# Stage seams, returned rows and set-up in a twelve-stage fp32 network kernel

### What does this kernel compute?

```python
x = x + diff_attention(layernorm(x))          # 8 heads, two maps each
x = x + sparse_ffn_gelu(layernorm(x))         # 8 experts, top 2, and a shared expert
x = x + causal_attention(layernorm(x))        # 16 heads of 8
x = x + sparse_ffn_gelu(layernorm(x))
x = x + single_head_attention(layernorm(x))
x = x + swiglu_layer(layernorm(x))            # attention, then 8 experts, top 2, and a shared one
x = x + recurrence_layer(layernorm(x))        # gated linear scan, then a gated mlp
x = x + swiglu_layer(layernorm(x))
```

### What was edited?

The clearing of a stage's semaphores moves from its close, where an all-engine barrier followed it, to the opening of the next block, and that barrier goes; one clearing and barrier stay at the end of the program. The set-up of attention transposes the first batch before the weights are in place and writes the constant parts of V and O behind them. The last four or five row sends of an attention stage move to the start of the expert stage, and in the full attentions the addition to X moves ahead of the last root. The expert stage transposes its first three batches in a row and computes the router's logits before the shared expert's first batch. ScalarE fetches and weighs the second returned row of each token; VectorE weighs the first and adds eight weighed tiles at once. The last expert stage stores the output by quarters in place of a separate stage.

```diff
 class Stage:
+    def block(self):
+        if Stage.closed:
+            self.nc.clear_and_free_semaphores(Stage.closed)
+        Stage.closed = []
+        return self.nc.Block()
     def close(self):
-        self.nc.clear_and_free_semaphores(self.sems)
-        self.nc.all_engine_barrier()
+        Stage.closed = self.sems
         self.ctx.close()
...
 def sparse_expert_stage(nc, tag, kind, G, w):
+    def fetch_results(eng, c, q):
+        src = YBUF[c * NTOK + q * NTOK // 4:c * NTOK + (q + 1) * NTOK // 4, :].rearrange("(t p) d -> p t d", p=P)
+        eng.dma_start(xs[c][:, q * 8:(q + 1) * 8, 0:D], src).then_inc(returned[q], 16)
...
         def _(sp):
-                for c in range(2):
-                    src = YBUF[c * NTOK + q * NTOK // 4:c * NTOK + (q + 1) * NTOK // 4, :].rearrange("(t p) d -> p t d", p=P)
-                    sp.dma_start(xs[c][:, q * 8:(q + 1) * 8, 0:D], src).then_inc(returned[q], 16)
+                fetch_results(sp, 0, q)
...
+            if "out" in w:
+                for q in range(4):
+                    sp.wait_ge(w_step, W_STEPS + 2 * q + 2)
+                    sp.dma_start(w["out"][q * NTOK // 4:(q + 1) * NTOK // 4, :].rearrange("(t p) d -> p t d", p=P), X[:, PAD + q * 8:PAD + (q + 1) * 8, :]).then_inc(stored, 16)
+                sp.wait_ge(stored, 64)
...
         def _(pool):
+            for n in range(EARLY * 2 * TPB - w["left"], EARLY * 2 * TPB):
+                send_rows(pool, G, n // 2, n % 2, sent)
...
         def _(act):
-            turned(0)
+            for n in range(3):
+                turned(n)
             shared(0)
-            turned(1)
-            turned(2)
...
+            for r in range(RING):
+                act.wait_ge(back[r], NBACK * ((NTILE + RING - 1 - r) // RING))
+            act.wait_ge(sh_added, NBLK * SHADD)
+            for q in range(4):
+                fetch_results(act, 1, q)
+            act.wait_ge(w_step, W_STEPS)
+            for q in range(4):
+                act.wait_ge(returned[q], 32)
+                for t in range(q * 8, (q + 1) * 8):
+                    last = act.activation(xs[1][:, t, 0:D], xs[1][:, t, 0:D], ACT.Identity, scale=W1_[:, t:t + 1])
+                last.then_inc(scaled, 1)
...
         def _(dve):
             norm_late()
             dve.wait_ge(consts_in, NCONST)
-            shared_part(0)
             dve.wait_ge(lg_psum, 1)
...
-            shared_part(1)
+            shared_part(0)
             dve.wait_ge(pos_psum, 1)
...
+            shared_part(1)
             shared_part(2)
...
-                for c, wc in enumerate((W0, W1_)):
-                    for t in range(q * 8, (q + 1) * 8):
-                        last = dve.scalar_tensor_tensor(X[:, PAD + t, :], xs[c][:, t, 0:D], wc[:, t:t + 1], X[:, PAD + t, :], ALU.mult, ALU.add)
-                    ch(last)
+                for t in range(q * 8, (q + 1) * 8):
+                    last = dve.scalar_tensor_tensor(X[:, PAD + t, :], xs[0][:, t, 0:D], W0[:, t:t + 1], X[:, PAD + t, :], ALU.mult, ALU.add)
+                ch(last)
+                dve.wait_ge(scaled, q + 1)
+                part = X[:, PAD + q * 8:PAD + (q + 1) * 8, :]
+                ch(dve.tensor_tensor(part, part, xs[1][:, q * 8:(q + 1) * 8, 0:D], ALU.add))
...
         def _(pe):
             turn(0)
-            pe.wait_ge(consts_in, NCONST)
-            shared_first(0)
             turn(1)
             turn(2)
+            pe.wait_ge(consts_in, NCONST)
             logits()
+            shared_first(0)
             shared_first(1)
+            places()
             shared_second(0)
             shared_first(2)
-            places()
...
 def attention_stage(nc, tag, kind, G, w):
         def _(pool):
-            while sends < EARLY * 2 * TPB:
-                send(sends)
-                sends += 1
             if diff:
                 head_root(NSEQ)
             next_root(NSEQ)
-            next_root(NSEQ + 1)
             if full:
                 pool.wait_ge(misc_read, NEND + 2)
                 pool.tensor_tensor(XS[:, NSEQ + S0 - 1, :, :], XS[:, NSEQ + S0 - 1, :, :], YS[:, NSEQ + S0 - 1, :, :], ALU.add)
+            next_root(NSEQ + 1)
...
         def _(act):
-            act.wait_ge(started, 1)
+            act.wait_ge(w_in, NWIN)
             x_turned(lead["T"], lead_bank["T"])
+            act.wait_ge(started, 1)
...
         def _(pe):
-            pe.wait_ge(started, 1)
             turn(0, lead["T"], lead_bank["T"])
+            pe.wait_ge(started, 1)
             project(lead["QK0"], 0, lead_bank["QK0"], lead["T"])
...
             pe.wait_ge(p_set, 1)
+            pe.wait_ge(o_set, 1)
```

More of the change, by code:

```diff
@@ L50 @@
 class Stage:
+    closed = []
     def __init__(self, nc):
@@ L243, in sparse_expert_stage @@
     outb, xtb, misc, posb = [st.bank(f"{tag}_{n}") for n in ("out", "xt", "misc", "pos")]
-    sh_out = [outb, posb]
+    sh_out, turn_bank = [outb, posb], [xtb, posb, misc, xtb]
     LATE = range(EARLY * TPB, NTT)
@@ L263, in sparse_expert_stage @@
     LAST = NTILE - 1
+    W_STEPS = 5 if gelu else 6
+    stored, scaled = sem("stored"), sem("scaled")
+    def fetch_results(eng, c, q):
+        src = YBUF[c * NTOK + q * NTOK // 4:c * NTOK + (q + 1) * NTOK // 4, :].rearrange("(t p) d -> p t d", p=P)
+        eng.dma_start(xs[c][:, q * 8:(q + 1) * 8, 0:D], src).then_inc(returned[q], 16)
     SHADD = 3 if gelu else 1
-    with nc.Block() as block:
+    with st.block() as block:
         @block.sync
@@ L332, in turned @@
                 act.wait_ge(xT_psum, n + 1)
-                act.activation(xT[n % 3][:, :], (misc if n == 2 else xtb)[:, :], ACT.Identity, scale=1.0 if gelu else nw[:, :]).then_inc(xT_ready, 1)
+                act.activation(xT[n % 3][:, :], turn_bank[min(n, 3)][:, :], ACT.Identity, scale=1.0 if gelu else nw[:, :]).then_inc(xT_ready, 1)
             def shared(n):
@@ L554, in _ @@
                 dve.wait_ge(returned[q], 32)
-                for c, wc in enumerate((W0, W1_)):
-                    for t in range(q * 8, (q + 1) * 8):
-                        last = dve.scalar_tensor_tensor(X[:, PAD + t, :], xs[c][:, t, 0:D], wc[:, t:t + 1], X[:, PAD + t, :], ALU.mult, ALU.add)
-                    ch(last)
+                for t in range(q * 8, (q + 1) * 8):
[4 more added lines that the diff above has]
+                ch(dve.tensor_tensor(part, part, xs[1][:, q * 8:(q + 1) * 8, 0:D], ALU.add))
+            assert ch.n == W_STEPS + 8
         @block.tensor
@@ L565, in turn @@
                     pe.wait_ge(xn_ready, 1)
-                if n > 0 and n != 2:
+                if n > 2:
                     pe.wait_ge(xT_ready, n)
-                bank = misc if n == 2 else xtb
+                bank = turn_bank[min(n, 3)]
                 for t in range(TPB):
@@ L734, in _ @@
             pool.iota(C["slot"][:, :], [[P, TILE // P]], base=0, channel_multiplier=1, **small)
[L735 to L745, removed]
     st.close()
@@ L827, in attention_stage @@
     ot_read, ob_full, mt_full, mt_read = sem("ot_read"), sem("ob_full"), sem("mt_full"), sem("mt_read")
+    v_step = sem("v_step")
     o_set, p_set, p_masked = sem("o_set"), sem("p_set"), sem("p_masked")
@@ L1000, in _ @@
                     pool.tensor_tensor(XS[:, b + S0 - 1, :, :], XS[:, b + S0 - 1, :, :], YS[:, b + S0 - 1, :, :], ALU.add)
-            while sends < EARLY * 2 * TPB:
-                send(sends)
-                sends += 1
+            assert sends == EARLY * 2 * TPB - w["left"]
             if diff:
@@ L1151, in _ @@
             for n in range(2):
[L1152 to L1155, removed]
+                last = dve.memset(wqk[n][:, :], 0.0)
+            last.then_inc(w_step, 1)
             norm(0)
@@ L1158, in _ @@
                 norm2(0)
[L1159 to L1163, removed]
             dve.wait_ge(c_pool, 2)
             dve.reduce_sum(colc[:, :], rows[:, :], AX)
-            if masked:
-                dve.tensor_copy(identb[:, :], ident[:, :])
-                dve.tensor_copy(maskS[:, :, :], mf[:, 0:2, :])
+            dve.wait_ge(w_step, 1)
             dve.wait_ge(w_in, NWIN)
@@ L1177, in _ @@
                 dve.memset(credit[:, 13:14], 0.0).then_inc(started, 1)
-            dve.wait_ge(started, 1)
+            if masked:
+                dve.tensor_copy(identb[:, :], ident[:, :])
+                dve.tensor_copy(maskS[:, :, :], mf[:, 0:2, :])
+            for k in range(2):
+                dve.memset(V[k][:, :, :, DV:VG], 0.0)
+            dve.memset(V[1][:, :, :, 0:DV], 0.0).then_inc(v_step, 1)
+            dve.memset(O[:, :, :, :], 1.0)
+            dve.wait_ge(v_step, 1)
+            for k in range(2):
+                last = dve.memset(V[k][:, :, :, DV:OV], 1.0)
+            last.then_inc(o_set, 1)
             if diff:
+                dve.wait_ge(started, 1)
                 dve.reduce_sum(lams[:, :], lamp[:, :, :].rearrange("p a (h d) -> p (a h) d", d=DH), AX).then_inc(w_step, 1)
@@ L2267, in network @@
```

(19 more changed lines are left out.)

### What does the profiler show before the change?

How to read it: one execution, slowest core, us unless ns; L and a number is a source line. 1 busy time by engine, 2 the same in 40 slices (tenths; PEclk the granted TensorE clock), 3 DMA queues, 4 the chain that set the end, 5 groups by cost and what they waited for, 6 DMA issues and landing times. The chain is left out here.

```text
span 2873.2 us, 70415 instructions
## 1 busy us (share of the span) xinstructions
PE 2482.2 (86%) x22636; PEld 1799.0 (63%) x22636; DVE 1818.2 (63%) x5297; ACT 1498.6 (52%) x3132; POOL 1200.3 (42%) x1908
## 2 busy tenths in 40 slices
PE   5999997996899998994899998894676799998894
PEld 3666664796677775993666665594233466665594
DVE  4677674545567774445677776566676577776565
ACT  3555553474465663673466665242364266665242
POOL 3556664553345554451222334363212222334363
PEclk9999998998999998997899999897777999999897
DMA  2000002123000003222000000223000000000234
GB/s 55 1 6 11 11 11 77 45 71 98 5 5 13 13 15 93 61 72 63 4 2 9 12 12 17 78 83 100 6 0 5 4 2 9 12 12 17 77 85 124
DMA packets 132217, 100.15 MB, mean 35 GB/s; under 512 B 23111, under 2 KB 119893, under 8 KB 131984
## 3 DMA queue, kind: packets, MB, share of 16 engines
q1 hardware_dynamic: 113680, 60.34, 8.0%
q0 software_dynamic: 18304, 36.88, 3.8%
HBM read 58.22 MB, written 40.76 MB: 34 GB/s over the span
## 5 line engine op out<-in xcount | busy, mean ns | idle before, releaser
L1043 ACT ACTIVATE A_Pm<-A_t 128x768 f32<-128x768 f32 (+1 forms) x512 | 469.7, 917 | 322.8 <-PE A_t L1392 319.6
L1384 PE MATMUL A_s<-A_K,A_Q 32*128 32x256 f32 (+1 forms) x4224 | 545.0, 375 | 12.0 <-DVE A_padm L1196 7.5
L1392 PE MATMUL A_t<-A_Q,A_K 32*128 32x256 f32 (+1 forms) x4096 | 526.8, 374 | 0.0
L1196 DVE TENSOR_REDUCE A_padm<-A_s 128x4 f32<-128x1024 f32 x264 | 323.7, 1226 | 163.9 <-PE A_s L1384 160.3
L1384 PEld LDWEIGHTS A_s<-A_K,A_Q 32*128 32x128 f32 x4224 | 322.0, 185 | 150.7 <-issue 69.8
L320 POOL DMA_INDIRECT ybuf<-F_yo,F_idx x284 | 297.7, 1048 | 251.2 <-DVE F_yo L508 144.5
L1392 PEld LDWEIGHTS A_t<-A_Q,A_K 32*128 32x128 f32 x4096 | 349.8, 184 | 6.2
L972 POOL TENSOR_SCALAR_AFFINE_SELECT A_Pm<-A_Pm 128x256 f32<-128x256 f32 x512 | 214.6, 442 | 315.7 <-ACT A_Pm L1043 314.9
L185 POOL DMA_INDIRECT xbuf<-xs,dst x256 | 265.9, 1039 | 175.3 <-DVE dst L181 115.2
L641 PE MATMUL F_hb<-F_xT,F_wt 128*128 128x128 f32 x2272 | 306.6, 278 | 2.5 <-DVE F_wt L518 1.2
L1419 PE MATMUL A_ot<-A_Pm,A_V 128*32 128x256 f32 (+3 forms) x3640 | 293.9, 387 | 11.8 <-POOL A_Pm L972 11.7
(11 more groups left out here) (396 smaller groups left out, 4655.8 us busy)
## 6 DMA issues: line engine op xcount, KB each, us to landing
F_xr<-xbuf SPq DMA_DIRECT2D x284, 68.0 KB
xs<-ybuf SPq DMA_DIRECT2D x32, 512.0 KB, 6.9
ybuf<-F_yo,F_idx POOLq DMA_INDIRECT x284
xbuf<-xs,dst POOLq DMA_INDIRECT x256, 2.3
F_WA<-in_L_ffn_ew SPq DMA_DIRECT2D x2, 2048.0 KB, 9.4
F_WA<-in_L_ffn_ew SPq DMA_DIRECT2D x16, 256.0 KB, 5.1
F_WA<-in_L_ffn_e_gate SPq DMA_DIRECT2D x2, 1024.0 KB, 5.7
F_WA<-in_L_ffn_e_up SPq DMA_DIRECT2D x2, 1024.0 KB, 8.0
```

Source lines behind the costliest of these rows:

```text
L1043: act.activation(Pm[r][:, j:j + 2, :], tbank[:, :].rearrange("p (j k) -> p j k", j=2)[:, :, 0:PW], ACT.Exp, scale=SCALE).then_inc(t_free, 1)
L1196: last = dve.reduce_max(padm[r][:, :, 2 * h:2 * h + 2, DH].rearrange("p t j -> p j t"), sbank[:, :].rearrange("p (j t k) -> p j t k", j=2, ...
L1384: last = pe.matmul(sbank[:, k * 512 + o:k * 512 + o + nk], Q1[q][r, c + t * P:c + (t + 1) * P], K1[q][r, c:c + nk], start=not masked, stop ...
L1392: last = pe.matmul(tbank[:, k * 512 + t * SEQ:k * 512 + (t + 1) * SEQ - q0], K1[q][r, c + t * P:c + (t + 1) * P], Q2[g % 2][r, q0:SEQ], st ...
```

### How fast was the old version?

| | before |
|---|---|
| median of 3 runs | 2869.83 us |
| the profiled execution: its own time | 2875.13 us |
| the profiled execution: its span | 2873.2 us |
| TensorE (PE) busy | 2482.2 us, 86% |
| VectorE (DVE) busy | 1818.2 us, 63% |
| ScalarE (ACT) busy | 1498.6 us, 52% |
| GpSimd (POOL) busy | 1200.3 us, 42% |

### What was expected?

The prediction priced the change where stages meet, not in the long loops: barrier 14, ends of attention 10, return of rows 11, store 5, attention set-up 6, expert opening 6, together 52 us, hence 2818 us; range 2797 to 2845.

### Did it help?

New time over old: 0.9882, so faster.

The changed kernel takes 2836.74 us (median of four runs, 2834.07 to 2841.28) where the kernel before took 2870.50 beside it (2869.5 to 2874.51). The ratio is 0.9882 with a 95% interval of 0.9869 to 0.9896: 34 us, or 1.2%, faster. The forecast was 2818 us in a range of 2797 to 2845. The profiled execution of the changed kernel took 2839.25 us, its span is 2837.5.

What follows compares the result with a forecast made beforehand.

Steps and rivals of the forecast that it cites:

- Weighing and store: Return of rows: ScalarE takes half the weighing, 3.7 us a quarter instead of 4.4, some 11 us; store about 5 us.
- The store's term: Output store: 2.1 MB took 7.2 us behind the last weighing; only the last quarter stays there, about 5 us.
- The barrier: Seams between stages: one barrier and the clearing leave the path, 1.0 us at each of 14 closes, 14 us.
- Ends of attention: Four attention ends: leftover sends move to the next stage and the X addition forward, about 2.5 us each, 10 us.
- The opening of the expert stages: Expert stages: routing comes perhaps 5 us earlier, but the shared expert on TensorE then bounds; 1.5 us a stage, 6 us.
- Set-up of attention: Attention starts: transposes and a copy, about 1.5 us, no longer run before the weights are spread; 4 x 1.5, 6 us.
- The way in which the time was to end on the other side: Barriers cost nothing, TensorE idles behind VectorE about 10 us each expert stage: about 2876 us; same 0.03, slower 0.03.

### Why the forecast held in direction and range, and where its sum was too large

The change made the kernel 34 us faster (ratio 0.9882, interval 0.9869 to 0.9896); the forecast was 52 us, to 2818, and the 2836.74 measured lie in its range of 2797 to 2845. The cause of the gain is waiting removed where stages meet. Put back one by one, the parts cost: the weighing and the store 12.1 us, the barriers 8.6, the ends of attention 7.8, the opening of the expert stages 4.6, the set-up of attention -0.3. Each of these is known to about 6 us, and their sum, 32.8 of 33.9 us, only to about 20. What bears it out are the lengths in the traces, for the changed kernel against the one with that part put back: weighing and store 13.6 us, seams 7.1, TensorE's waits at the ends of attention 8.1, start of the tile loops 3.2, first scores of attention 2.5. They make 34.5 us, where the spans of the kernels before and after differ by 35.7.

- **Weighing and store, forecast 11 + 5, measured 12.1.** The forecast had ScalarE take half of the weighing, so that VectorE needs 3.7 us a quarter in place of 4.4, and had all but the last quarter of the store run beside the weighing. The mechanism was right, and the sum right in part by luck. VectorE's eight weighings of 2.19 us and one addition of 1.23 make 3.4 us a quarter, less than forecast; but the returned rows come at 303 GB/s, 3.5 us for a quarter of 1.05 MB, so ScalarE waits about 1 us before two of the quarters. The weighing went from 17.8 to about 15.0 us, the 2.8 us a stage that were forecast, and begins 0.5 us later, so 2.3 are left, 9.1 in four stages. That the rows bind was missed, though the kernel before already showed them at 303 GB/s: they were in by about 2854.2 us, 3.9 us before VectorE began the last quarter. A second issuing queue brought no more: 303 to 313 GB/s with SyncE alone in the kernel before, 303 to 317 with both. The Trainium skill, "DMA: Bandwidth & Descriptors", section "Issuing engines are not separate DMA queues", says that transfers from different engines run on the same 16 DMA engines and interleave; this trace agrees. The store's term was right: what lies behind the last weighing fell from 10.7 to 5.7 us, 4.5 of it by the quarters and the rest with the store's own stage.
- **The barrier, forecast 14, measured 8.6.** The term gave a barrier and the clearing 1.0 us, out of a seam of 4.9, at 14 closes. Both factors were too large. One barrier stays at the end and one went with the store's stage, so twelve seams remain; and with the barrier put back into the changed kernel the seams from attention to experts grew from 3.92 to 4.58 us, those behind the expert stages from 0.52 to 1.20, the others by about 0.5, which is 7.1 us together. One long seam was taken as the measure of all, though the seams before three of the later stages took only 0.8 us in the kernel before, barrier and all. Most of the 4.9 us is not the barrier: 3.9 remain, and 0.3 went with the old ends of attention.
- **Ends of attention, forecast 10, measured 7.8.** The forecast moved four or five sends, and the addition to X, off the way to POOL's last work. Right in mechanism: with the old ends TensorE waited 34.9 us in total at the entry of the four expert stages, without them 26.8. The forecast counted 2.5 us for all four stages. The two full ones gave that (5.0 to 2.5 us from the last projection to POOL's last start) and the causal one 1.5; the differential one gave nothing, 2.3 us in either kernel, since its last send began at 450.3 us of the stage, nine before the last projection. Not forecast are 0.3 us a stage by which the seam itself is shorter without the old ends (3.9 against 4.2).
- **The opening of the expert stages, forecast 6, measured 4.6, with the wrong shape.** The forecast saw that TensorE's shared expert bounds while POOL sends, and gave every stage 1.5 us. In truth the gelu stages lose about 1 us each and the swiglu stages gain 2.0 to 3.2 against the old opening, 3.2 us in all. In the gelu stages the shared expert lasts until 68 to 70 us and nobody waits for rows; there the new order only costs, since TensorE opens with transposes and the router's small products at the 1.2 GHz level until 11 to 14 us into the stage, where the old order reached 2.4 GHz after 5 to 7 (and fell back once for 3 to 4 us in three of the four). In the swiglu stages the tile loop did wait for rows, and these are sent 2 to 3 us earlier: the first tile's wait of 4.6 to 5.0 us with the old opening is gone, and with it the fall of the clock to 0.62 that followed in the last stage.
- **Set-up of attention, forecast 6, measured -0.3.** This is the term that failed. It took the whole 1.5 us of the transposes and their copy as off the path in all four stages, as if the batch were ready long before the weights. In the two full stages it is not: the first transposes wait for VectorE's normalised batch and start 6.95 us into the stage in place of 7.64, so 0.7 us is all there was to win, and the first scores (13.1 to 13.7 and 12.8 to 13.7 us over five kernels with the new set-up, 13.5 and 13.2 with the old) show none of it clear of their scatter. The first attention stage does gain some 2 us (14.6 to 15.4 against 17.1) and the causal one about 0.5. Part of the scatter is TensorE's clock: in the last attention stage the third projection took 1.91 us in the changed kernel, at the 1.2 GHz level, and 1.03 to 1.05 in the four other kernels with the same set-up. The changed kernel also ran at 0.50 from about 21 to 28 us into that stage, where the kernel before did not; with the old set-up put back the fall was there too, so the set-up is not what brings it, and its cause stays open.

The way in which the time was to end on the other side, barriers that cost nothing and a VectorE that holds up TensorE by 10 us in every expert stage, did not come: the barriers cost 8.6 us by the runs and 7.1 by the seams, and the chain of waits through the last expert stage's opening runs over TensorE's own work, while in the changed kernel no tile loop starts more than 1.4 us later.

### What carries over to other kernels?

Price a seam by its shortest example, not by its longest: a barrier was worth 0.5 to 0.7 us a stage here, and the shortest seams, barrier and all, took 0.8, while a seam behind POOL's work keeps 3.9 us without it. Before an operation is counted as moved off the path, ask what it waits for next: the transposes that no longer waited for the weights waited for the normalised batch, and won 0.7 us instead of 1.5. Before work is split between two engines, ask what the transfer behind them allows: at 3.5 us a quarter the rows were already close to the 4.4 us of the one engine. And moving small operations to the front of a stage can cost more than it brings: in the gelu stages, where nobody waited for the rows, TensorE stayed at 1.2 GHz until 11 to 14 us instead of 5 to 7, and the tile loop began about 1 us later.

### What was not expected of the hardware?

- A seam behind POOL's last work takes 3.8 to 3.9 us without the barrier (4.2 with the old ends of attention), one behind VectorE's last work 0.3 to 0.5 us, in the same program. No load, transfer or operation stands in those 3.9 us in the trace. What POOL or the others do in them was not tried, and stays open.
- ScalarE issues four loads of 512 KB in a row, and the last two hold it up. The chain of waits in F4 after the change (ACTq is ScalarE's issuing):

```profile
2811.89 2.34 ACTq L275
...
2814.26 3.19 ACTq L275
...
2817.55 2.46 ACT xs L414 x8
```

The first of the four took 0.47 us. ScalarE was free at 2817.45, 0.37 us after VectorE had begun on the first rows (2817.08), so issuing from a computing engine was not free here.
- TensorE's granted clock fell to 0.50 once more, some 20 us into a full attention stage, in eleven of the sixteen such stages over the eight traces. In the last one, one less the granted clock, summed over the first 64 us, came to 6.8 us without that fall and to 8.5 to 10.2 with it, so an estimate of what the fall costs is 1.7 to 3.4 us a stage at most. What brings it was not settled.
